# Softmax context two pairs at a time inside the first attention's last twelve steps, with K's turned exponentials copied by ScalarE there

## The diff under test

The attention becomes a class whose four engine programs run at the head of the block of `experts`, so that the two block ends between the stages are gone. Its loop ends four steps earlier, and steps 20 to 31 stand unrolled. From chunk 21 on ScalarE instead of VectorE copies K's turned exponentials out of PSUM. The context is made in two groups of two pairs: the first in steps 20 to 26, the second begun in steps 29 and 30 and finished among the first chunks of `Apply`. Weighting the sums and folding the eight chunks moves from VectorE to GpSimd, the copy of the turned context to ScalarE. `Apply` begins in step 28: 8 weights, 7 products and 6 adds lie in the attention. The tables for the experts are made in steps 0 to 3 (GpSimd four operations a step; two products and two copies in step 3).

```diff
+def steps(eng, ahead, step, between=None, behind=None, start=None, tail=0):
...
+    last = (NCH - ahead) // SIDES - tail
     with eng.Fori(1, last) as k:
...
+    def steps(self, eng, step, behind=None):
+        steps(eng, 6, step, behind=behind, tail=1)
...
+    def by_scalar(self, i):
+        return isinstance(i, int) and i > 20
...
+        def step(k, u):
+            i, two, four, _ = chunk(k, u, 0)
+            if live(i):
+                pe.wait_ge(s.ekt, i + 1)
+                if self.by_scalar(i):
+                    pe.wait_ge(s.kxs, i)
+                elif after(i, 2):
+                    pe.wait_ge(s.kxs, i - 1)
+                for t in range(T):
...
+        def behind(s_):
+            if s_ == 3:
+                ctx.fold_tables(pe)
+            elif s_ == 25:
+                ctx.turn(pe, FIRST_TWO)
+            elif s_ == 26:
+                ctx.product(pe, FIRST_TWO)
+            for i in apply_early(s_, 1):
+                if i == 0:
+                    pe.wait_ge(s.cent, NCH)
+                apply.product(pe, i)
+        self.steps(pe, step, behind)
...
+                nc.scalar.activation(m.Y[:, cols(i)], self.xsP[:, :], ACT.Copy).then_inc(s.xs, 1)
+            i, two, _, _ = chunk(k, u, 1)
+            if live(i) and self.by_scalar(i):
+                act.wait_ge(s.ktp, i + 1)
+                act.wait_ge(s.kx, i - 1)
+                nc.scalar.copy(self.ekT[two], self.ktP[:, :]).then_inc(s.ekt, 1)
...
+        def behind(s_):
+            if s_ == 3:
+                ctx.tables_out(act)
+            elif s_ == 21:
+                ctx.factors(act, FIRST_TWO)
+            elif s_ == 25:
+                ctx.turned_back(act, FIRST_TWO)
+            elif s_ == 30:
+                ctx.factors(act, LAST_TWO)
+        self.steps(act, step, behind)
+    def run_gpsimd(self, pool, apply):
+        m, norm, ctx = self.m, self.norm, self.context
+        pool.wait_ge(m.w_in, 16)
+        ctx.zeros(pool)
+        prep = ctx.table_pieces(pool)
...
+        def behind(s_):
+            if s_ == 0:
+                pool.wait_ge(self.out.mw_in, 16)
+            if 0 <= s_ < SIDES:
+                for _ in range(4):
+                    next(prep)
+            elif s_ == 22:
+                ctx.scale(pool, FIRST_TWO)
+            elif s_ == 23:
+                ctx.fold(pool, FIRST_TWO, (4,))
+            elif s_ == 24:
+                ctx.fold(pool, FIRST_TWO, (2, 1))
+            for i in apply_early(s_, 2):
+                if i == 0:
+                    ctx.wait_done(pool, FIRST_TWO)
+                apply.weights(pool, i)
+        self.steps(pool, step, behind)
...
+            i, two, _, _ = chunk(k, u, 1)
+            if live(i) and not self.by_scalar(i):
+                dve.wait_ge(s.ktp, i + 1)
+                if after(i, 2):
+                    dve.wait_ge(s.kx, i - 1)
+                nc.vector.tensor_copy(self.ekT[two], self.ktP[:, :]).then_inc(s.ekt, 1)
+            i, two, _, _ = chunk(k, u, 2)
...
+        def behind(s_):
+            if s_ in (20, 29):
+                ctx.distances(dve, FIRST_TWO if s_ == 20 else LAST_TWO)
+            elif s_ in (22, 30):
+                ctx.totals(dve, FIRST_TWO if s_ == 22 else LAST_TWO)
+            elif s_ == 26:
+                ctx.weights(dve, FIRST_TWO)
+            for i in apply_early(s_):
+                apply.add(dve, i)
+                if i > 0:
+                    apply.stats(dve, i - 1)
+        self.steps(dve, step, behind)
+APPLY_EARLY = {28: (0, 1), 29: (1, 2), 30: (2, 4), 31: (4, 6)}
+EARLY = 6
+def apply_early(s, ahead=0):
+    if s not in APPLY_EARLY:
+        return range(0)
+    lo, hi = APPLY_EARLY[s]
+    return range(lo + ahead if lo else 0, hi + ahead)
...
+    def distances(self, dve, pairs):
+        m, v = self.m, self.nc.vector
+        lo, hi = PER * pairs[0], PER * pairs[1]
+        for nmax, made, bias, at in ((self.r.nmk, self.a0.mk, "bk0", 0), (self.r.nmq, self.a0.mq, "bq0", NCH)):
+            dve.wait_ge(made, hi)
+            self.link(dve, v.tensor_scalar(self.d[:, at + lo:at + hi], nmax[:, lo:hi], m.w(bias), None, ALU.subtract))
+        d = self.chunks_of(self.d, pairs)
+        self.link(dve, v.tensor_reduce(self.pairs_of(self.nM, pairs), d, AX.X, ALU.min))
+        self.link(dve, v.tensor_tensor(d, self.each(self.nM, pairs), d, ALU.subtract))
+    def factors(self, act, pairs):
+        act.wait_ge(self.s.d, self.LINKS * self.group(pairs) + 4)
+        self.nc.scalar.activation(self.chunks_of(self.r.f, pairs), self.chunks_of(self.d, pairs), ACT.Exp).then_inc(self.s.f, 1)
+    def totals(self, dve, pairs):
+        v = self.nc.vector
+        f, sums, tot = self.chunks_of(self.r.f, pairs), self.chunks_of(self.r.sums, pairs), self.pairs_of(self.tot, pairs)
+        dve.wait_ge(self.s.f, self.group(pairs) + 1)
+        dve.wait_ge(self.a0.eq, PER * pairs[1])
+        self.link(dve, v.tensor_tensor(sums, sums, f, ALU.mult))
+        self.link(dve, v.tensor_reduce(tot, sums, AX.X, ALU.add))
+        self.link(dve, v.reciprocal(tot, tot))
+        self.link(dve, v.tensor_tensor(f, f, self.each(self.tot, pairs), ALU.mult))
+    def scale(self, pool, pairs):
+        pool.wait_ge(self.s.d, self.LINKS * self.group(pairs) + 8)
+        pool.wait_ge(self.a0.kxs, PER * pairs[1])
+        kx = per_token(self.kx)[:, PER * pairs[0]:PER * pairs[1], :]
+        self.link_pool(pool, self.nc.gpsimd.tensor_tensor(kx, kx, spread(self.r.f[:, PER * pairs[0]:PER * pairs[1]], C), ALU.mult))
+    def fold(self, pool, pairs, halves):
+        v = self.kx.rearrange("p (a j c) -> p a j c", j=PER, c=C)[:, pairs[0]:pairs[1], :, :]
+        for n in halves:
+            self.link_pool(pool, self.nc.gpsimd.tensor_tensor(v[:, :, 0:n, :], v[:, :, 0:n, :], v[:, :, n:2 * n, :], ALU.add))
+    def turn(self, pe, pairs):
+        pe.wait_ge(self.s.p, 4 * (self.group(pairs) + 1))
+        for a in range(*pairs):
+            at = (a - pairs[0]) * P
+            mm = self.nc.tensor.transpose(self.tpP[self.group(pairs)][0:C, at:at + P], self.kx[:, a * PER * C:a * PER * C + C], self.m.w("I"))
+        mm.then_inc(self.s.tp, 1)
+    def turned_back(self, act, pairs):
+        act.wait_ge(self.s.tp, self.group(pairs) + 1)
+        self.nc.scalar.copy(self.kxnT[0:C, pairs[0] * P:pairs[1] * P], self.tpP[self.group(pairs)][0:C, :]).then_inc(self.s.t, 1)
+    def product(self, pe, pairs):
+        pe.wait_ge(self.s.t, self.group(pairs) + 1)
+        for a in range(*pairs):
+            at = (a - pairs[0]) * C
+            mm = self.nc.tensor.matmul(self.kvP[self.group(pairs)][:, at:at + C], self.kxnT[0:C, a * P:(a + 1) * P], self.m.w("WV0T")[0:C, :],
+                                       start=True, stop=True)
+        mm.then_inc(self.s.kv, 1)
+    def weights(self, dve, pairs):
+        dve.wait_ge(self.s.kv, self.group(pairs) + 1)
+        dve.wait_ge(self.s.zero, 1)
+        for h in range(2):
+            q = slice(h * C, (h + 1) * C)
+            self.link(dve, self.nc.vector.tensor_tensor(
+                self.kv[q, :].rearrange("p (a f) -> p a f", f=P)[:, pairs[0]:pairs[1], h * C:(h + 1) * C],
+                self.kvP[self.group(pairs)][q, :].rearrange("p (a c) -> p a c", c=C),
+                self.m.w("BV0")[q, :].unsqueeze(1).to_broadcast([C, 2, C]), ALU.add))
+    def wait_done(self, eng, pairs):
+        eng.wait_ge(self.s.d, self.LINKS * (self.group(pairs) + 1))
+    def zeros(self, pool):
+        self.nc.gpsimd.memset(self.kv, 0.0).then_inc(self.s.zero, 1)
...
+    def __init__(self, nc, m, r):
+        self.nc, self.m, self.r = nc, m, r
         self.s = m.sems("z0", "zw", "z", "y", "st")
         self.zw = [m.work[:, PAIRS * P + a * P:PAIRS * P + (a + 1) * P] for a in range(2)]
+    def bank(self, i):
+        return self.m.PS[(i % 2) if i < APPLY_FIRST + 2 else 2 + 2 * (i % 2)][:, :]
...
@@ -1303,8 +1437,14 @@
                     nc.gpsimd.tensor_tensor(part(1, 3), copies(gates, 3), part(0, 3), ALU.subtract).then_inc(s.g, 1)
                     pool.wait_ge(s.g, SPLITS * pair + 8)
                     nc.gpsimd.tensor_tensor(part(2, 2), copies(rest, 2), part(1, 2), ALU.subtract).then_inc(s.g, 1)
-            for i in range(APPLY_FIRST + 4):
+            attend_first.run_gpsimd(pool, apply)
+            for i in range(EARLY + 2, APPLY_FIRST + 4):
+                if i == EARLY + 2:
+                    context.scale(pool, LAST_TWO)
+                elif EARLY + 3 <= i <= EARLY + 5:
+                    context.fold(pool, LAST_TWO, (4 >> (i - EARLY - 3),))
                 apply.weights(pool, i)
+            context.wait_done(pool, LAST_TWO)
             def behind(s):
...
@@ -1464,12 +1606,17 @@
                 gates_pool(k, u, 2, ND)
                 multiply(k, u, 2)
                 multiply(k, u, 3)
-            for i in range(APPLY_FIRST + 2):
-                if i == PER + 1:
+            attend_first.run_tensor(pe, apply)
+            for i in range(EARLY + 1, APPLY_FIRST + 2):
+                if i == PER + 2:
```

(323 more changed lines are left out.)

4 lines of the change are left out of this document (1 added, 3 removed).

## The program it belongs to

```python
Q = softmax(xs @ Wq.T + bq, axis=1)      # over the tokens
K = softmax(xs @ Wk.T + bk, axis=1)
V = xs @ Wv.T + bv
KV = einsum('bsc,bsd->bcd', K, V)        # the context, one per image
Z = einsum('bsc,bcd->bsd', Q, KV)
x = x + group_norm(xs + Z)               # xs = layer norm of x over channels
```

## Where the time went without the edit

| | before |
|---|---|
| median of 3 runs | 782.24 us (782.17 to 782.62) |
| profiled execution, own time | 781.13 us |
| span in its profile | 779.3 us |
| PE, DVE, ACT, POOL busy | 87%, 83%, 60%, 58% |
| mean granted TensorE clock | 0.957 of full |

### One profiled run, no edit

The page is one execution under the profiler, slowest core; times in us unless marked ns, Lnnn a source line. Parts: engine busy times, 40 slices in busy tenths (PEclk is TensorE's granted clock), DMA queues, the critical chain, the costliest instruction groups (busy, mean ns, idle before and its releaser), DMA issues. The chain is left out here.

```text
span 779.3 us, 17480 instructions
## 1 busy us (share of the span) xinstructions
PE 676.2 (87%) x4218; PEld 391.9 (50%) x4246; DVE 647.7 (83%) x1908; ACT 471.0 (60%) x1040; POOL 450.2 (58%) x903
## 2 busy tenths in 40 slices
PE   5999999388599998999999889999987999958970
PEld 3666665224344444444434324777764555537860
DVE  4999997599878878878877877878868999968987
ACT  3666665027677877777777323666653565638970
POOL 3555552524567777777777765666633566640670
PEclk9999999599899999999999999999999999998995
DMA  5222120003445444444443411555535344410019
GB/s 190 74 68 67 67 68 1 28 0 103 126 123 136 134 112 132 110 132 122 123 135 101 115 54 41 151 176 162 167 78 176 149 176 166 184 55 1 1 67 366
DMA packets 45794, 86.42 MB, mean 111 GB/s; under 512 B 6448, under 2 KB 6576, under 8 KB 45616
## 3 DMA queue, kind: packets, MB, share of 16 engines
q1 hardware_dynamic: 45744, 85.85, 35.6%
HBM read 18.71 MB, written 16.78 MB: 46 GB/s over the span
## 5 line engine op out<-in xcount | busy, mean ns | idle before, releaser
L318 POOL TENSOR_TENSOR YA<-YA 128x512 f32<-128x512 f32 x96 | 100.2, 1043 | 110.1 <-DVE YA L305 77.2
L1497 DVE TENSOR_TENSOR YA<-PS,YA 128x512 f32<-128x512 f32 x192 | 125.2, 683 | 21.5 <-PE PS L1397 17.4
L272 DVE BATCH_NORM_STATS2 YA<-PS 128x6 f32<-128x64 f32 x768 | 109.4, 215 | 22.6 <-PE PS L264 12.5
L1417 PE MATMUL PS<-YA 128*64 128x512 f32 x512 | 123.8, 605 | 0.0
L1335 ACT ACTIVATE YA<-YA,small 64x256 f32 (+1 forms) x128 | 107.4, 839 | 4.6 <-DVE small L1140 1.3
L1272 POOL TENSOR_TENSOR YA<-YA 128x512 f32<-128x512 f32 x64 | 81.6, 1277 | 33.0 <-ACT YA L1325 33.0
L309 ACT ACTIVATE YA<-YA,W 128x8 f32<-128x8 f32 x96 | 28.5, 297 | 80.3 <-POOL YA L292 80.3
L264 PE MATMUL PS<-W,YA 128*128 128x128 f32 x384 | 61.6, 285 | 13.4 <-DMA YA<-x_dram 8.5
L1397 PE MATMUL PS<-YA 128*128 128x512 bf16 x171 | 62.0, 384 | 9.0 <-DVE YA L1497 3.6
L305 DVE TENSOR_TENSOR YA<-PS,YA 128x512 f32<-128x512 f32 x96 | 65.2, 679 | 5.0 <-POOL YA L286 2.4
L1325 ACT COPY YA<-PS 128x512 f32<-128x512 f32 x64 | 37.6, 588 | 50.8 <-PE PS L1417 47.6
(11 more groups left out here) (199 smaller groups left out, 1587.5 us busy)
## 6 DMA issues: line engine op xcount, KB each, us to landing
YA<-YA SPq DMA_DIRECT2D x192, 128.0 KB, 2.3
YA<-x_dram SPq DMA_DIRECT2D x64, 256.0 KB, 2.8
X<-YA SPq DMA_DIRECT2D x64, 256.0 KB, 2.3
YA<-X SPq DMA_DIRECT2D x32, 256.0 KB, 2.4
x_scratch<-YA SPq DMA_DIRECT2D x32, 256.0 KB, 2.3
out_dram<-X SPq DMA_DIRECT2D x16, 512.0 KB, 5.3
W<-wpk_dram SPq DMA_DIRECT2D x1, 1032.0 KB, 6.5
YA<-mpk_dram SPq DMA_DIRECT2D x1, 778.0 KB, 6.1
```

Of the source, the lines that this page charges most:

```text
L272: ins = nc.vector.bn_stats(side.st[par][:, 6 * g:6 * (g + 1)], side.tok[par][:, g * C:(g + 1) * C])
L318: nc.gpsimd.tensor_tensor(views(side.xT[four]), views(side.xT[four]), groups(side.rstd[par]), ALU.mult).then_inc(s.norm, 1)
L1417: mm = nc.tensor.matmul(moP[h * C:(h + 1) * C, :], mw("WE")[:, e * C:(e + 1) * C], xg[2 * e + h], start=False, stop=(e == E // 2 - 1), ski ...
L1497: nc.vector.tensor_tensor(xg[q], gbD[q % 2][:, :], dup[four][q % 2], ALU.mult).then_inc(s.xgd, 1)
```

## On the chip

Change in run time: -2.2%.

The changed kernel takes 764.42 us (median of 4 runs, 764.03 to 766.57) against 782.2; the ratio is 0.9781, with a 95% interval of 0.9766 to 0.9796. Its profiled execution took 764.53 us, with a span of 762.7.

The account below looks back on a forecast made before the run. TensorE was taken to set the attention's full steps, with the gain behind them: about 22 us saved, less about 3 and 1 to 2, leaves 17 to 18 saved, so 764.5 us, range 758 to 771.

Parts of the forecast that it names:

- the 34.3 us between the last sum and the experts: From the attention's last sum (135.55) to the experts' first operation (169.88): 18.4 us until the first add, then 16.
- the 0.7 us copy taken from VectorE: In the attention's full steps: shortens no step by itself, but makes room for the context's small operations.
- The slowdown that the prediction feared from ScalarE's copy: Longer loop of waits through TensorE and exponentials: 1.7 us per unrolled step, 20 in all, some 785 us; slower 0.03.
- the stretch behind the last sum: Between attention and experts: the later of VectorE's and GpSimd's lines, factors ending some 12 us behind, saving about 22.
- 4 to 5 us of costs ahead of it: In the attention: about 3 us in the draining steps, plus 1 to 2 us for tables and GpSimd's long operations.
- VectorE's line: Behind the last sum: four or five adds and as many 0.7 us statistics, about 7 us, and some 4 of factors.
- the early start of Apply: First two pairs' context ready before the attention ends, so adds and products of Apply start in its draining steps.
- six of the ten adds as out of the way: Of the ten adds ahead of the group norm factors, six are under way before the attention ends.
- the draining steps: The attention's last steps, with fewer chunks under way: VectorE's and TensorE's early adds and products cost about 3 us.
- GpSimd's share of the cost: Tables in steps 0 to 3 and GpSimd's long operations in steps 22 to 24: 1 to 2 us.
- the context's small operations: In the attention's steps: they fit into the room made by taking the 0.7 us copy from VectorE.
- The stages behind are unchanged: From the experts on: no time gained or lost, so the sum is 17 to 18 us saved.

## Looking back

### Why the prediction's sum was right, and which of its steps were wrong

**The main cause.** The kernel is faster (764.4 us against 782.2) because the first chunks of Apply, which need only the context of the first two pairs, no longer wait for a chain that starts at the attention's last sum. With the early adds left out and Apply made to wait for the last two pairs' context as well, the kernel took 776.2 us against 766.5, and the experts began 10.6 us later behind the attention's first sum. The rest of the 17.1 us: one chain for all four pairs, behind the attention but in the same block, took 779.5 us, and its experts began 3.0 us earlier than before; taking the first two pairs out of that chain, with the small operations moved into the attention's steps and the weighting to GpSimd, gained 3.6 more.

**The path was read rightly.** The prediction named the 34.3 us between the last sum and the experts, with TensorE busy 4.10 of 16 us, as the place of the gain, and said that the 0.7 us copy taken from VectorE shortens no step, since TensorE sets it. The full steps stay at 3.8 us. The room it makes is worth little: with VectorE copying throughout, the experts began 1.5 us later behind the first sum. The slowdown that the prediction feared from ScalarE's copy, 1.7 us a step, did not come.

**The sum was right because two misses cancel.** The prediction had the stretch behind the last sum shrink from 34.3 to 12 us, a saving of 22, and 4 to 5 us of costs ahead of it. Measured were 10.5 us, a saving of 23.9, and a last sum 6.7 us later: 17.2 saved, where 17 to 18 were forecast. That the two came out even is luck. Behind the last sum VectorE's line was the later one, as GpSimd's last fold ended at 149.3, ahead of the group norm's second product. It held six of the ten adds, not the four or five counted, but an add with its statistics took 1.2 us there and not 1.4.

**The step that failed is the early start of Apply.** The prediction counted six of the ten adds as out of the way, against 3 us for the draining steps. Only four came ahead of the last sum, and the early start cost 5.0 us: in the trace the products, 5.1 us of them ahead of the last sum, stand in TensorE's queue in front of the attention's next step, and two of them hold it up by another 0.63 and 1.11 us while they wait for VectorE's adds, some of it time in which TensorE waits without them too. With the early start taken away the last sum came 5.0 us earlier and the experts at the same time (129.8 against 129.9 us behind the first sum). In the profiled executions it is worth nothing; the medians, 766.5 without it and 764.4 with it, do not exclude up to 2 us.

**GpSimd's share of the cost was too large.** For the tables and for its long operations in steps 22 to 24 the prediction had 1 to 2 us. The tables cost 0.7 us, and the long operations left no delay behind: the sum of chunk 20 came 0.71 us later than before, that of chunk 26 0.72.

**A cost was put at nothing.** The prediction had room for the context's small operations in the steps. The first two pairs' product and its sum, in a step in which TensorE has no idle time, made the last sum some 0.8 us later; with all of that context from the weighting on moved behind the attention, and no early start, it came that much earlier than with the early start alone left out.

**"The stages behind are unchanged" was off by a little.** The last two pairs' context now ends on VectorE behind the group norm factors (0.64 us of waiting and 0.61 of work at 153.28), in a stretch in which VectorE runs adds and statistics almost without a gap. The first product of the experts' norm comes 12.8 us behind their first operation instead of 11.0 (165.5 against 180.9 in all). Where that sum stood ahead of the first product of Apply, with Apply waiting for both groups, the distance was 11.0 us again; what the rest of the 1.8 us is made of stays open. By the span's end 0.6 of them are still missing. It also means that of the 10.6 us of the main cause 8.9 are left at this product.

**The clock and the block ends are the smaller part.** The granted clock from 136 to 152 us rose from 0.59 to 1.00. Adds of Apply follow each other every 1.19 us in both kernels (156.85 and 158.04 before, 143.56 and 144.75 after), at the pace of VectorE's add and statistics, but the first two come slower where TensorE has hardly worked before. With Apply waiting for both groups TensorE was granted 0.53, near its lower level of 1.2 GHz, from 147.2 to 151.0, after 8.5 us of the chain in which it worked 1.8; the first add came 2.15 us behind its product and the second 1.61 behind the first. With that wait gone and no early start it was granted 1.00 from 136.7 to 139.0, and they came after 1.16 and 0.86. So some 1.7 of the 10.6 us are the clock, brought about by the same wait. The block ends are a part of the 3.0 us that the kernel with one chain gained; no run has them alone.

### What to carry to other kernels

When a serial chain stands between two pipelined stages, ask which of its inputs the first work behind it really needs: splitting the reduction into two groups hid one half in the stage before and the other beside the stage behind. Work that is started early needs free time on its engine, as what stands behind it in the queue waits for it: here the products put into the draining steps of a pipeline pushed that pipeline out by what they saved. And look for the engine that runs steps ahead of the others: GpSimd did the first group's weighting and folding at no cost that the trace shows.

### What the runs showed of the hardware

One operation of GpSimd on 128x128 elements took 2.54 us in the kernel before, at 141.07, while VectorE multiplied 2,048 columns of two SBUF operands in 2.29 us; the same form took 0.40 us at 138.37 in that kernel, and 0.40 us at 27.02 in the changed one.

```profile
138.37 0.40 POOL L1025 TENSOR_TENSOR YA<-YA 128x128 f32<-128x128 bf16 x1
...
141.07 2.54 POOL L1031 TENSOR_TENSOR YA<-YA 128x128 f32<-128x128 bf16 x1
```

The Trainium skill, SBUF — State Buffer, section "SBUF: two separate sides", says that an operation of VectorE with two SBUF inputs and one of GpSimd that reads SBUF shut each other out for the whole instruction; the trace agrees, with 2.54 against 0.40 us.

The same instructions at the kernel's start did not always begin at the same time: the turn of the second chunk, which waits for x, started at 6.02 us in the changed kernel and at 7.43 with VectorE copying, and the first sum of the attention came between 22.67 and 25.25 us over the seven profiles. Differences of this size and below are therefore read behind that sum, not from the span.
